# Two chained recurrences: the first layer in 64 stretches of 8 steps, second-layer gates and gated z in PSUM

## What was changed

Layer 0 goes over 64 stretches of 8 steps: the lead is 6 steps, the 32 steps after it are four sweeps, and every product, tanh and copy of a step has 64 columns per block instead of 32 (38 steps for 46). The x products are made one step at a time, between the steps of the lead, instead of four steps at a time. Layer 1 follows 5 steps behind instead of 6. In rounds 1 to 4 the sigmoid is written back into its PSUM bank, the product gate * z is made by VectorE from PSUM into PSUM (before: by GpSimd in SBUF), and a step's two halves share one PSUM bank, one wait and one tanh. The bank is filled for the next round only after that product. The first two steps of round 4 run beside the last steps of layer 0. In rounds 5 to 8 the work of a step is as before, with its waits in another order. GpSimd keeps only z = x + h.

```diff
-SPANS, LONG, LEAD = 32, 16, 14
-CHUNKS, STEPS, ROUNDS = 64, 8, 8
-HALVES = LONG // STEPS
+CHUNKS, STEPS = 64, 8
+LEAD, SWEEPS, ROUNDS = 6, 4, 8
 PIECE = 2
 PIECES = STEPS // PIECE
-GROUP = 4
+GROUP = 2
 AGREE = 2.0 ** -17
 STORE_ENDS = 2, 4, 6, 7, 8
 BANK = 512
 BURST = 8
 DMA_INC = 16
 TILE = 64
-L0_STEPS = 2 * LONG
-LAG = 6
+L0_STEPS = SWEEPS * STEPS
+LAG = 5
+ALONE = 5
...
+X_AHEAD = [(t + 2) % STEPS for t in range(-LEAD, 0)] + [(1 - LEAD) % STEPS]
 def place(j):
-    return (j + LEAD) % LONG
+    return (j + LEAD) % STEPS
...
+        together, gated_ring = mixed
...
+        def whole(bank):
+            return bank[:, 0:NC * CHUNKS].rearrange("p (c r) -> p c r", c=NC)
+        def ring(n, p):
+            begin = p % 2 * PIECE * NC * CHUNKS
+            return gated_ring[:, begin:begin + PIECE * NC * CHUNKS].rearrange("p (s c r) -> p s c r", c=NC, r=CHUNKS)
...
                 pool.wait_ge(h0_known, h0_done(t))
-                nc.gpsimd.tensor_tensor(z_of(t % LONG), x_of(t % LONG), end0(t % LONG, last), ALU.add).then_inc(z_ready, 1)
-            def gate_z(n, p):
-                pool.wait_ge(gate_ready, job(n, p))
-                nc.gpsimd.tensor_tensor(piece(gated, p), piece(gate, p), piece(z, p), ALU.mult).then_inc(gated_ready, 1)
+                if t >= STEPS:
+                    pool.wait_ge(gated_ready, job(t // STEPS, t % STEPS // PIECE))
+                nc.gpsimd.tensor_tensor(z[:, t % STEPS, :, :], x_of(t % STEPS), end0(t % STEPS, last), ALU.add).then_inc(z_ready, 1)
...
-            for t in range(-STEPS - 1, L0_STEPS):
+            for t in range(-1, L0_STEPS):
                 add_z(t, t == L0_STEPS - 1)
-                since = t - (LAG - 1)
-                if since >= 0 and since % PIECE == 0 and since // STEPS < 3:
-                    gate_z(since // STEPS + 1, since % STEPS // PIECE)
-            for p in range(PIECES):
-                gate_z(4, p)
 
         @block.tensor
...
+            def multiply_x_ahead(i):
+                multiply_x(gates_bank[i % PIECES], X_AHEAD[i]).then_inc(x_multiplied, 1)
+            def recur0(t):
+                pe.wait_ge(h0_known, h0_done(t - 1))
+                if t > 1 - LEAD:
+                    pe.wait_ge(seeded0, t + LEAD - 1)
+                for o in range(NC):
+                    for c in range(NC):
+                        done = block_of(sum0(t)[:, o * CHUNKS:(o + 1) * CHUNKS], start0(t % STEPS)[:, c, :], wh_sb, c, o)
                 done.then_inc(summed0, 1)
...
+            def final_z(p, os=range(NC)):
+                if 0 in os:
+                    pe.wait_ge(z_ready, z_done(L0_STEPS - STEPS + PIECE * p + 1))
+                    pe.wait_ge(seeded1, PIECES * 3 + p + 1)
+                done = multiply_z(p, os)
+                if NC - 1 in os:
+                    done.then_inc(z_summed, 1)
+            def final_h(p):
+                pe.wait_ge(kept, PIECES + p + 1)
+                wait_h1(4, p)
+                multiply_h(4, p).then_inc(summed1, 1)
...
-            multiply_x(mixed[0], 0, 0, 1).then_inc(first_multiplied, 1)
-            multiply_x(gates_bank[0], 0, 0, GROUP).then_inc(x_multiplied, 1)
+            multiply_x(together, -LEAD % STEPS).then_inc(first_multiplied, 1)
+            multiply_x(sum0(1 - LEAD), (1 - LEAD) % STEPS)
             pe.wait_ge(second_loaded, DMA_INC)
+            multiply_x_ahead(0)
             for t in range(1 - LEAD, L0_STEPS):
                 recur0(t)
-                n = t + LEAD
-                if n <= 6:
-                    part, o = (n + 1) // 2, (n + 1) % 2
-                    if part == 2 and o == 0:
+                i = t + LEAD
+                if i < len(X_AHEAD):
+                    if i == 2:
                         pe.wait_ge(third_loaded, DMA_INC)
-                    done = multiply_x(gates_bank[part], part, 0, GROUP, [o])
-                    if o == 1:
-                        done.then_inc(x_multiplied, 1)
+                    multiply_x_ahead(i)
+                if t == 1:
+                    pe.wait_ge(xw_ready, len(X_AHEAD) + 2)
+                    for p in range(PIECES):
+                        wiped_bank = fill(gates_bank[p][:, 0:PIECE * NC * CHUNKS])
+                    wiped_bank.then_inc(wiped, 1)
 
                 since = t - (LAG - 3)
                 if 0 <= since < STEPS:
                     p, o = since // PIECE, since % PIECE
                     if since == 0:
                         pe.wait_ge(w1z_loaded, DMA_INC)
-                        pe.wait_ge(seeded1, PIECES)
                     if o == 0:
                         pe.wait_ge(z_ready, z_done(PIECE * p + 1))
+                        pe.wait_ge(seeded1, p + 1)
                     done = multiply_z(p, [o])
                     if o == 1:
-                        done.then_inc(summed1, 1)
...
+                if t == 26:
+                    final_z(0, [0])
+                if t == 27:
+                    final_z(0, [1])
+                if t == 28:
+                    final_h(0)
+                if t == 29:
+                    final_z(1, [0])
+                if t == 30:
+                    final_z(1, [1])
+                if t == 31:
+                    final_h(1)
...
+            def first_step0(t, bank):
+                for c in range(NC):
+                    tanh = nc.scalar.activation(h0[:, t % STEPS, c, :], bank[:, c * CHUNKS:(c + 1) * CHUNKS], ACT.Tanh, bias=bias0_cols[:, c:c + 1])
+                tanh.then_inc(h0_known, 1)
 
             def step1(n, k):
+                act.wait_ge(mixed_ready, NC + h1_done(n, k))
+                nc.scalar.activation(state1(n, k), whole(together), ACT.Tanh).then_inc(h1_ready, NC)
...
+            def gate_in_place(n, p):
+                if n > 1:
+                    act.wait_ge(summed1, job(n - 1, p))
+                else:
+                    act.wait_ge(kept, p + 1)
+                nc.scalar.activation(bank_piece(p), bank_piece(p), ACT.Sigmoid).then_inc(gate_ready, 1)
...
-            def keep(p):
+            def keep(p, last=False):
+                act.wait_ge(z_summed, (PIECES if last else 0) + p + 1)
                 nc.scalar.activation(piece(pre, p), bank_piece(p), ACT.Copy).then_inc(kept, 1)
 
-            def seed1(n, p, bias=False):
-                if n > 0:
+            def seed1(n, p):
+                if n in (1, 2, 3, 4):
+                    act.wait_ge(gated_ready, job(n, p))
+                if n > 4:
                     act.wait_ge(gate_ready, job(n, p))
-                nc.scalar.activation(bank_piece(p), bias1[:, :, :, :] if bias else piece(pre, p), ACT.Copy).then_inc(seeded1, 1)
+                nc.scalar.activation(bank_piece(p), bias1[:, :, :, :] if n in (0, 3) else piece(pre, p), ACT.Copy).then_inc(seeded1, 1)
...
+                    step1(n, k)
                     if n == SLOPED and k == STEPS - 1:
                         square(k)
+                    if k % PIECE == 1:
+                        seed1(n, k // PIECE)
                 since = t - (LAG - 1)
-                if 0 <= since < 3 * STEPS:
+                if 0 <= since < 3 * STEPS and since % PIECE == 0:
                     n, p = since // STEPS + 1, since % STEPS // PIECE
-                    if since % PIECE == 0:
-                        open_gate(n, p)
-                        if n == 1:
-                            keep(p)
-                    elif n > 1:
-                        seed1(n, p, bias=n == 3)
-                if t == L0_STEPS - 3:
-                    act.wait_ge(z_summed, 1)
-                    keep(0)
-                if t == L0_STEPS - 1:
-                    act.wait_ge(z_summed, 2)
-                    keep(1)
...
 
+            def gate_z(n, p):
+                dve.wait_ge(gate_ready, job(n, p))
+                dve.wait_ge(z_ready, z_done(STEPS * (n - 1) + PIECE * p + 1))
+                nc.vector.tensor_tensor(ring(n, p), bank_piece(p), piece(z, p), ALU.mult).then_inc(gated_ready, 1)
             def mix(n, k):
-                if n > 4:
-                    dve.wait_ge(gated_here, STEPS * (n - 5) + k + 1)
-                elif k % PIECE == 0:
-                    dve.wait_ge(gated_ready, job(n, k // PIECE))
+                p = k // PIECE
+                if k == 0:
+                    dve.wait_ge(starts_ready, NC * n)
+                else:
+                    dve.wait_ge(h1_ready, h1_done(n, k - 1))
+                dve.wait_ge(gated_ready, job(n, p))
+                for c in range(NC):
+                    mixed_c = nc.vector.scalar_tensor_tensor(whole(together)[:, c, :], before1(n, k)[:, c, :], leak[:, c:c + 1], ring(n, p)[:, k % PIECE, c, :],
+                                                             ALU.mult, ALU.add)
+                mixed_c.then_inc(mixed_ready, NC)
...
+                    if k % PIECE == 0:
+                        gate_z(n, k // PIECE)
                     mix(n, k)
                     if n == SLOPED:
...
+            n = 4
+            for k in range(2, STEPS):
```

(141 more changed lines are left out.)

226 lines of the change are left out of this document (91 added, 135 removed).

## The program it belongs to

```python
# x: (4, 512, 256), cond: (4, 256); all float32
# layer 0, over t = 0..511
h = tanh(x[t] @ Wx + b0 + h @ Wh0)            # h starts as cond
z[t] = x[t] + h
# layer 1, over t = 0..511
gate = sigmoid(h1 @ Wh1.T + z[t] @ Wz1.T + b1)  # h1 starts as cond
h1 = tanh(h1 * (1 - alpha) + gate * z[t])
out[t] = z[t] + h1
```

## The kernel as it stood

| | before |
|---|---|
| median of the runs, us | 122.24 |
| the profiled execution, us | 122.32 |
| its span (slowest core, core 4), us | 120.5 |
| mean granted TensorE clock, core 4 | 0.855 |
| spans of the 8 cores, us | 118.4 to 120.5 |
| busy share PE, DVE, ACT, POOL | 78%, 52%, 49%, 21% |
| round 1 of layer 1: first mix starts at, us | 37.05 |
| round 4: first mix starts at, us | 76.92 |
| round 5: first mix starts at, us | 85.74 |

### One profiled run, no edit

One profiled execution on the slowest core, in us unless ns is written; L12 is line 12 of the kernel. 1 busy time (PEld: TensorE's weight loads), 2 busy tenths in 40 slices (PEclk: granted clock), 3 DMA queues, 4 the chain that ended last, 5 costly groups with the idle time before them and its releaser, 6 DMA issues.

```text
span 120.5 us, 3755 instructions; the slowest of 8 cores (118.4 to 120.5 us)
## 1 busy us (share of the span) xinstructions
PE 93.5 (78%) x1472; PEld 76.5 (63%) x1472; DVE 62.4 (52%) x287; ACT 58.6 (49%) x264; POOL 25.5 (21%) x63
## 2 busy tenths in 40 slices
PE   5969975778999993799869998959666868778920
PEld 1557865668997772676749988848544646556300
DVE  0044442121144464534484353337899999999710
ACT  4012122332247555454535463677687979787000
POOL 2000133222145643234134352343000000000000
PEclk9999999555579999555555699999999999999998
DMA  3970000000000000000000000000000000013000
GB/s 120 220 179 10 0 0 5 0 0 0 5 0 11 0 0 5 0 5 3 0 0 5 0 5 0 5 0 0 5 5 0 0 0 0 5 46 113 23 0 11
DMA packets 1461, 2.38 MB, mean 20 GB/s; under 512 B 160, under 2 KB 800, under 8 KB 1440
## 3 DMA queue, kind: packets, MB, share of 16 engines
q1 hardware_dynamic: 1440, 2.10, 6.5%
HBM read 1.58 MB, written 0.52 MB: 17 GB/s over the span
## 4 chain that ended last, share of the span: by engine, by line
PE 38%; DVE 30%; ACT 15%; issue 7%; POOL 5%; POOLq 1%
PE acc L240 21%; DVE mixed L567 15%; PE gates_bank L240 10%; POOL gated L224 5%; ACT h L400 3%; PE acc L277 3%; PE acc L280 3%; ACT h L448 3%; ACT h L470 3%; DVE gated L575 3%; ACT gate L413 3%; DVE slopes L580 2%; DVE acc L547 2%; DVE moves L598 1%; ACT squares L409 1%
## 5 line engine op out<-in xcount | busy, mean ns | idle before, releaser
L240 PE MATMUL gates_bank<-h,w1h_sb 128*64 128x128 f32 x512 | 40.1, 298 | 9.3 <-ACT h L470 7.8
L240 PEld LDWEIGHTS acc<-h,second_sb 128*64 128x64 f32 x688 | 32.3, 173 | 16.3 <-issue 8.2
L240 PE MATMUL acc<-h,second_sb 128*64 128x32 f32 x688 | 35.3, 252 | 9.3 <-DVE acc L547 4.1
L240 PEld LDWEIGHTS gates_bank<-h,w1h_sb 128*64 128x64 f32 x512 | 31.3, 150 | 13.3 <-issue 9.8
L567 DVE SCALAR_TENSOR_TENSOR mixed<-h,leak,gated 128x64 f32<-128x64 f32 x128 | 31.4, 291 | 15.0 <-POOL gated L224 14.6
L400 ACT ACTIVATE h<-acc 128x64 f32<-128x64 f32 x42 | 9.4, 225 | 26.1 <-PE acc L240 25.8
L470 ACT ACTIVATE h<-mixed 128x64 f32<-128x64 f32 x80 | 16.5, 225 | 7.1 <-DVE mixed L567 6.5
L547 DVE COPY acc<-xw 128x64 f32<-128x64 f32 x45 | 9.9, 224 | 16.4 <-ACT h L400 14.6
L448 ACT ACTIVATE h<-mixed 128x64 f32<-128x64 f32 x48 | 9.6, 224 | 12.1 <-DVE mixed L567 11.8
L224 POOL TENSOR_TENSOR gated<-gate,z 128x256 f32<-128x256 f32 x16 | 11.7, 732 | 12.5 <-ACT gate L413 12.5
L413 ACT ACTIVATE gate<-gates_bank 128x256 f32<-128x256 f32 x32 | 12.2, 381 | 0.0
(11 more groups left out here) (56 smaller groups left out, 51.3 us busy)
## 6 DMA issues: line engine op xcount, KB each, us to landing
first_sb<-first_dram SPq DMA_DIRECT2D x1, 388.0 KB, 3.0
second_sb<-second_dram SPq DMA_DIRECT2D x1, 384.0 KB, 5.1
out_dram<-out_cols SPq DMA_DIRECT2D x3, 128.0 KB, 1.9
third_sb<-third_dram SPq DMA_DIRECT2D x1, 256.0 KB, 5.8
w1z_sb<-w1z_dram SPq DMA_DIRECT2D x1, 256.0 KB, 6.9
w1h_sb<-w1h_dram SPq DMA_DIRECT2D x1, 256.0 KB, 7.1
out_dram<-out_cols SPq DMA_DIRECT2D x2, 64.0 KB, 2.3
```

What stands on the lines that cost most here:

```text
L240: done = nc.tensor.matmul(out_rows[TILE * i:TILE * (i + 1)], w[:, c, o * P + TILE * i:o * P + TILE * (i + 1)], rows, start=start, stop=Fal ...
```

## Expected

Until round 5, in-order waits between PE, DVE and ACT bound the kernel, no single engine. Terms: -13.5 + 3 + 5 - 2 + 2 = -5.5, less about half a microsecond: 122.24 - 5 = 117.2 us, range 112.5 to 121.2.

## Measured

The kernel now needs 6.2% less time.

The changed kernel takes 114.92 us in the median of four runs (114.73 to 115.17), beside 122.41 us for the kernel before on the same chip (122.12 to 122.98): a ratio of 0.938, 95% interval 0.934 to 0.943, so 7.5 us less. The page of the profile after: its span, the busy time of each engine, and the granted clock over 40 equal slices (2.8 us each). PEld is TensorE's loading of weights.

A forecast was written before the change was run, and what follows sets the result against it.

The forecast's parts named there:

- The start: Layer 0's lead: nine steps fewer ahead of layer 1, round 1 starting near 23.5 us instead of 37.05, 13.5 us gained.
- The clock: Layer 0's lead: full clock expected, with an x product beside every step and z products right behind; no separate size.
- Round 1: Layer 1's steps lose their split: two steps take about 3.1 us instead of 2.48, costing 3 us.
- Round 2: Refill, sigmoid, gated product and mixes join the round's ring: 21 us instead of 15.6, 5 lost.
- Round 3: Third round of layer 1, 14.4 us at clock 0.79: gains about 2 us by a higher clock.
- Round 4: Fourth round of layer 1: steps without their split cost about 2 us.
- Rounds 5 to 8: Last four rounds of layer 1: expected to stay as they were, no gain or loss.
- The strongest way to the other side: Rounds 1 to 3: early lower clock, 1.9 us of matmuls a step for 1.5, 6 us back, near 123.5; slower overall 0.08.
- wiping banks: Allowance of about half a microsecond for wiping banks and the joined start, taken off the 5.5 us gain.

## Review

### Why the prediction came out right in sum and not in its parts

The forecast was 117.2 us in a range of 112.5 to 121.2; the kernel takes 114.92 us, beside 122.41 us before. It named the source (fewer first-layer steps ahead of the second layer, at a higher clock) and the giving back in rounds 1, 2 and 4.

The main cause of the 7.5 us: eight steps of the first layer's lead are gone from the path. With the lead put back to 14 steps in the changed kernel, and nothing else, round 1 of the second layer starts at 28.27 instead of 19.51 us and the kernel takes 123.07 us; the whole gain is those 8.8 us. The second source is the clock in the lead. The old kernel, with products of zeros on TensorE there and in round 2, held full clock in the lead, started round 1 3.6 us earlier and took 118.3 us. If the two add, they are 12.4 of the 14.5 us by which the start moved. Of the other 2.1 us about 0.6 is the order of two waits ahead of TensorE's products: with the old order in the changed kernel round 1 started at 20.15 us. The rest (one step less of distance, about 1.1, and the x products) was not run alone.

- The start. The forecast had 13.5 us gained, from 37.05 to 23.5 us; the timeline has 14.5, from 34.05 to 19.51. Both ends were wrong by 3 to 4 us and the errors cancelled, which is luck. The time before was misread: a chain of waits shows only the pieces on it, and the first mix on it was the round's third step. The time after was given without its working. Its 13.5 us for nine steps is 1.5 us a step, which is what a step of the old lead took at the lower clock (1.47 us, 22.29 to 23.76); a step of the new one took 1.07 us with an x product beside it.
- The clock. It was expected to hold because an x product stood beside every step of the lead. It holds without one: with the lead of 14 steps, seven steps of the recurrence alone ran at a granted clock of 1.00 with TensorE busy 4.80 of 7.50 us, where the old kernel fell to 1.2 GHz after four such steps of 32 columns each. The wide steps ran at full clock and took no longer; which of the differences between the two kernels holds the clock was not run alone. The old kernel with the added products of zeros had a mean clock of 1.00 until round 1 on seven of eight cores, for about 0.80 without them. The Trainium skill, page "TensorE: Matmul & The Clock Gate", section "What's actually happening", says that the gate follows how busy the array has lately been; the run with the added products agrees.
- Round 1: +3 us forecast, +2.3 measured. Two steps took 3.28 us for the 3.1 that was counted (the sigmoid had been taken for 0.3 us and took 0.38, and the gaps were larger), and the mechanism was borne out by parts: with the steps split in halves the round took 11.23 instead of 12.72 us, with the bank's refill moved behind the sigmoid 11.64.
- Round 2: 21 us forecast, 20.7 measured, but the loss was 2.6 and not 5 us, since the round before took 18.1 us; the 15.6 us was a window that began 2.4 us into it. The 18.1 us held a cost of the lower clock: for five of the eight steps the chain went through a recurrence of 1.09 us at 1.2 GHz. Where the old kernel with the added products had full clock through the round it took 17.0 us, so the clock cost 1.1 us there, and against full clock the new round is 3.7 us longer. In the new round the clock does not set the pace: no product of TensorE is on the chain, and cores with a mean clock of 0.67 to 0.83 took 20.4 to 20.8 us. With the steps in halves it took 19.8 us on five cores and 20.40 on the slowest; with the refill behind the sigmoid it stayed (20.74 us). What else came in, by the chain, is the gated product, now VectorE's 0.43 us for every two steps, where GpSimd's was not on the chain of this round. That is argued from the chain and was not run alone.
- Round 3: -2 forecast, -2.3 measured, and the reason given, a higher clock, is shown for a part only. In the old kernel with the added products, cores with a mean clock of 0.87 or 0.88 in this round took 13.5 to 13.8 us, for 14.3 at 0.79 without them. The changed kernel took 12.04 us at a full clock as well as at 0.90. Its chain has steps of 1.43 us with no product of TensorE in them, where the old one went through a recurrence and a gate product back to back, 1.71 us a step, while the clock was low. What the rest of the gain owes to which edit stays open.
- Round 4: this is the step that failed. +2 us was forecast and +4.6 came. The count had mixes, tanh and the sigmoid, and left out TensorE. In ScalarE's order the copy that keeps the gates' product with z stood behind a tanh, and TensorE's product with the states of the round before, 1.12 us on the chain, waited for that copy, three times in the round. With the copies one tanh earlier the round took 11.50 instead of 13.39 us and the kernel 112.9 us.
- Rounds 5 to 8 were to stay. They became 0.8 us shorter, by the order of the waits. With the old order put back the kernel took 116.0 us, 1.1 more, and rounds 6 and 7 took 6.03 and 6.04 us again instead of 5.84.
- The strongest way to the other side, the lower clock through rounds 1 to 3 with twice the columns, did not come: the clock was 1.00 through round 1, and on the slowest core low from about 42 to 48 us, in round 2, where TensorE does not set the pace, and for some 3 us at the start of round 3.

From the forecast's -5.0 us to the span's -7.6: the start 1.0 too small a gain, round 1 charged 0.7 too much, round 2 2.4 too much, round 3 0.3 too small a gain, round 4 charged 2.6 too little, 0.8 of waits left out, 0.5 set aside for wiping banks that is already in the start, and an end 0.6 longer that nobody looked for. The sum came near because these errors have both signs, and that too is luck.

### What to carry to other kernels

In a serial chain whose step is set by fixed costs, widen the step and take fewer: a step of 64 columns took what one of 32 did (1.06 us), once the order of waits had made its gap 0.10 us shorter, and TensorE ran at 2.4 GHz in it. Read the start of a stage from the timeline of its engine, not from the chain of waits, before a gain is counted from it. Look at every core before saying what the clock did: with the products of zeros added to the old kernel the two slowest cores were the two whose clock stayed low in round 2. On an engine that runs in order, put nothing that another engine waits for behind an instruction that waits itself: one copy moved past one tanh was worth 2 us here, and one refill moved behind the sigmoid 1.8 us.

### What the runs showed of the hardware that was not expected

- An instruction behind two waits started 0.04 us after the tanh that released it when the late one was waited for first, and 0.14 us after it when the late one came last in the program. With the old order put back in the changed kernel the gap was 0.14 us again, a step of the lead took 1.14 instead of 1.07 us, and rounds 6 and 7 took 0.2 us more each.
- The sixteen matmuls of a 64-column step took 0.71 us where sixteen of 32 columns took 0.67 us, and its tanh 0.29 us for 0.23. The step as a whole was no longer, as the gap behind the tanh was shorter (0.04 us for 0.14).
- The granted clock held at 1.00 over 7.5 us in which TensorE was busy for 64% (4.80 of 7.50 us) with products of 64 columns, and fell to 0.50 on the slowest core of the old kernel after some 4 us of such steps with 32 columns, busy for about 63% (0.67 of 1.06 us).
- The cores of one execution do not get the same clock. In the old kernel with the added products of zeros, two cores had a mean of 0.81 in round 2 and took 18.04 and 18.15 us for it, and six had 1.00 and took 17.0 us. The two had spans of 116.5 us and the six 114.0 to 114.8 us, so two of eight cores set the kernel's time.
